# Layer normalisations and the tail of the routing, moved from VectorE to GpSimd in the second loop of a small transformer tower

## The chip, the cores and the metric

One core of one Trainium2 chip runs the whole program. The metric is device time in microseconds from launch to end, the median of the runs. A profile is one separate execution, recorded by the hardware profiler; its span runs from the first to the last instruction. The engines are TensorE (PE, its weight loads PEld), VectorE (DVE), ScalarE (ACT), GpSimd (POOL) and SyncE (SP), which here only issues DMAs. Each engine runs its own instructions in order, and semaphores connect them.

## The reference

128 images of 128 tokens pass through a tower of five blocks, in float32. The first two (a convolutional tokenizer, and an attention with a distance effect) are the first loop of the kernel. The last three, each `h = h + block(layernorm(h))`, are its second loop:

```
h = h + moe(layernorm(h))        # router: top 2 of 8 experts; out = tokens + sum of weight * expert
h = h + window_attn(layernorm(h))  # 4 heads, window of 16 keys, rotary, RMS norm of q, k, v
h = h + routed_ffn(layernorm(h))   # one of 16 weight sets per image, plus a shared one, 2 layers

# moe, the routing:
logits = tokens @ router_w.T
rw, re = top_k(softmax(logits), 2);  rw = rw / rw.sum()
combine[token, re] = rw
out = tokens + sum_e combine[:, e] * (gelu(tokens @ w1[e] + b1[e]) @ w2[e] + b2[e])
```

The normalised tokens are `(h - mean) * rstd` for each token; the two weights of the routing are `w1 = 1 / (1 + e)` and `w2 = w1 * e` with `e = exp(second logit - first logit)`.

## The kernel before

The second loop (`layer_stage`) works on pairs of images: 64 pairs, [128 partitions, 2, 64] values a pair, all of them already in SBUF (`h_all`). It is a software pipeline of depth 12. What is called a body here is one call of `body(t, par, live)` on each engine: in body t the engine works on pair t for the first stage, on pair t-1 for the next, and so on to pair t-12 for the last. `each_pair` (L51) writes 20 bodies out straight, then runs a hardware loop with four bodies in each pass (44 bodies, 11 passes), then writes out 12 more to empty the pipeline. The order of the instructions within a body is written out by hand on each engine, and so is each wait: `after(engine, semaphore, count)`. On TensorE `freed` adds a wait for the last reader of the PSUM bank that a product will overwrite (banks M0, M1, Q0, S, Tb are shared by several stages).

The stages, by their names in the code:

- MoE (`m_`): VectorE copies the pair (L1000, `hcur`), takes statistics (L1011, L1016), ScalarE makes `rstd` with Ln and Exp (L1255, L1257), VectorE normalises into `tok` (L1098). TensorE turns it (L1357), ScalarE copies (L1252), TensorE gives the logits (L1388). VectorE finds the two largest (L1135, L1180 to L1187), ScalarE takes the exponential `e12` (L1224), VectorE writes the mask `eq` (L1110), `den` and its reciprocal `w1` (L1145).
- The tail of the routing, on VectorE: `w2` (L1148), the mask times the weights (L1159, two), their sum into columns 96 to 103 of `tok` (L1164), and that sum split into three parts of bfloat16 size: copy to bfloat16 (L1167), rest (L1170), copy (L1173), rest (L1176, semaphore `m_s2`). Each waits for the one before it. TensorE then turns `tok` again (L1305, which waits for `m_s2`), ScalarE copies it (L1204, L1205), TensorE makes the expert products (L1375), ScalarE the Gelu between two table loads (L1265, L1267), TensorE the spread weights (L1299), VectorE their product (L1006), TensorE the second expert products (L1323, L1325), and VectorE adds (L1036, `hA`).
- Windowed attention (`w_`): statistics (L1040, L1045), `rstd` (L1241, L1243), normalisation into `x` (L1105), then q, k, v (L1312), RMS norm (L1213, L1031, L1228, L1051), rotary (L1060, L1078, L1079, L1091), scores (L1368), softmax (L1083, L1087, L1261, L1117, L1125, L1140), values (L1345, L1350), rotation back (L1067), output (L1382), sum (L1122, `hB`).
- Routed layers (`r_`): statistics (L1021, L1026), `rstd` (L1248), normalisation into `rx_` (L1131), turn (L1412), copy (L1281, `rxT`), three layers (L1330, L1394, L1429 with ScalarE's L1238, L1271, L1217: H1, H2, H3), output (L1399), sum (L1154, `fin`), which SyncE stores.

GpSimd has four instructions in a body: the routed weights plus the shared ones (L977, `weff`), `hA` plus a bias (L981, `hAb`), `hB` plus a bias (L985, `hBb`) and the first residual (L989, `hres`). SyncE fetches the routed weights of pair t-8 and stores the result of pair t-12.

Of the kernel before, what the change touches and what calls it, by code (L numbers as in the profile page):

```python
# [25 lines left out]
NEXP = 8  # L26
# [791 lines left out]
def layer_stage(st, c):  # L818
# [20 lines left out]
    eq, part = sb("eq", [128, 2, 2, 2, NEXP]), sb("part", [128, 2, 2, 2, NEXP], BF16)  # L839
    G = sb("G", [128, 2, NP, 2 * T])  # L840
# [38 lines left out]
    with ExitStack() as first:  # L879
# [14 lines left out]
        with nc.Block() as block:  # L894
# [16 lines left out]
            def _(dve):  # L911
# [24 lines left out]
                dve.wait_ge(zeroed, 4)  # L936
# [12 lines left out]
    with nc.Block() as block:  # L949
        @block.sync  # L950
        def _(sp):
            sp.wait_ge(ready, 1)

            def body(t, par, live):
                if live(8):
                    after(sp, s["r_weff"], t - 9)
                    n = sp.value_load(rx[0:1, bass.ds(t - 8, 1)], min_val=0, max_val=NRT)
                    sp.dma_start(wsel[:, (par - 8) % 2].rearrange("p l n -> p (l n)"), a["r_wr"][bass.ds(n, 1)].rearrange("e p n -> (e p) n")).then_inc(w_loaded[(par - 8) % 2], 16)
                if live(12):
                    after(sp, s["r_fin"], t - 11)  # L960
                    for g in range(2):
                        sp.dma_start(out[bass.ds(2 * (t - 12) + g, 1)].rearrange("b (s t) d -> t (b s) d", s=2),
                                     fin[64 * g:64 * g + 64, (par - 12) % 4]).then_inc(stored[(par - 12) % 4], 16)
            each_pair(sp, 12, body, 4, 20)
            for k in range(4):
                sp.wait_ge(stored[k], 32 * PAIRS // 4)

        @block.gpsimd
        def _(pool):
            pool.wait_ge(ready, 1)  # L970

            def body(t, par, live):
                if live(10):
                    after(pool, s["r_H3"], t - 11)
                    after(pool, s["r_l2"], t - 11)
                    after(pool, w_loaded[(par - 10) % 2], loads(t - 10, (par - 10) % 2))
                    pool.tensor_tensor(weff[:, (par - 10) % 2], wsel[:, (par - 10) % 2], ws[:], ALU.add).then_inc(s["r_weff"], 1)  # L977
                if live(5):
                    after(pool, s["m_h"], t - 4)
                    after(pool, s["w_h"], t - 8)  # L980
                    pool.tensor_tensor(hAb[:, (par - 5) % 4], hA[:, (par - 5) % 4], wbias[:].unsqueeze(1).to_broadcast([128, 2, D]), ALU.add).then_inc(s["w_b"], 1)  # L981
                if live(8):
                    after(pool, s["w_h"], t - 7)
                    after(pool, s["r_fin"], t - 11)
                    pool.tensor_tensor(hBb[:, (par - 8) % 4], hB[:, (par - 8) % 4], bo[:].unsqueeze(1).to_broadcast([128, 2, D]), ALU.add).then_inc(s["r_b"], 1)  # L985
# [4 lines left out]
            each_pair(pool, 10, body, 4, 20)  # L990

        @block.vector
        def _(dve):
# [3 lines left out]
            def body(t, par, live):  # L997
                if live(0):
                    after(dve, s["m_res"], t - 1)
                    dve.tensor_copy(hcur[:, par % 2], h_all[:, bass.ds(t, 1)].rearrange("p u s d -> p (u s) d")).then_inc(s["m_copy"], 1)  # L1000
                if live(5):
                    after(dve, s["m_cb"], t - 4)
                    after(dve, s["m_gelu"], t - 4)
                    for k in range(2):
                        g = G[:, (par - 5) % 2, 2 * k:2 * k + 2].rearrange("p e n -> p (e n)")
                        i = dve.tensor_tensor(g, g, psum[:, 2 + k], ALU.mult)  # L1006
# [11 lines left out]
                if live(9):  # L1018
                    after(dve, s["w_h"], t - 8)
                    for k in range(2):  # L1020
                        i = dve.bn_stats(stats[:, 2, k], hB[:, (par - 9) % 4][:, k])  # L1021
                    i.then_inc(s["r_stats"], 1)
                    dve.wait_ge(ready, 1)
                    after(dve, s["r_stats"], t - 8)
                    for k in range(2):
                        i = dve.bn_aggr(mv[:, 2, (par - 9) % 2, k], stats[:, 2, k])  # L1026
                    i.then_inc(s["r_var"], 1)
                if live(6):
                    after(dve, s["w_sq"], t - 5)
                    after(dve, s["w_rn"], t - 7)  # L1030
                    dve.tensor_reduce(ms[:, (par - 6) % 2], sq[:].rearrange("p k (g c) -> p (k g) c", c=C1), AX_X, ALU.add).then_inc(s["w_ms"], 1)  # L1031
                if live(5):
                    after(dve, s["m_down"], t - 4)
                    after(dve, s["m_res"], t - 4)
                    after(dve, s["w_b"], t - 8)
                    dve.tensor_tensor(hA[:, (par - 5) % 4], M0[:, 0:128].rearrange("p (s d) -> p s d", s=2), hres[:, (par - 5) % 4], ALU.add).then_inc(s["m_h"], 1)  # L1036
                if live(5):
                    after(dve, s["m_h"], t - 4)
                    for k in range(2):
                        i = dve.bn_stats(stats[:, 1, k], hA[:, (par - 5) % 4][:, k])  # L1040
                    i.then_inc(s["w_stats"], 1)
                    dve.wait_ge(ready, 1)
                    after(dve, s["w_stats"], t - 4)
                    for k in range(2):
                        i = dve.bn_aggr(mv[:, 1, (par - 5) % 2, k], stats[:, 1, k])  # L1045
                    i.then_inc(s["w_var"], 1)
                if live(6):
                    after(dve, s["w_rn"], t - 5)
                    for k in range(2):
                        vk = qkv[:, (par - 6) % 4, k].rearrange("p (g c) -> p g c", g=NG)  # L1050
                        i = dve.tensor_tensor(vk, vk, rn[:, (par - 6) % 2, NG * k:NG * k + NG].unsqueeze(2).to_broadcast([128, NG, C1]), ALU.mult)  # L1051
                    i.then_inc(s["w_n"], 1)
                if live(6):
                    after(dve, s["w_n"], t - 5)
                    for k in range(2):
                        g = slice(NG * k, NG * k + NG)
                        v = qkv[:, (par - 6) % 4, k].rearrange("p (g c) -> p g c", g=NG)
                        x1, x2 = v[:, :, C1 - ROT:C1:2], v[:, :, C1 - ROT + 1:C1:2]
                        for n, xn in enumerate((x1, x2, x1, x2)):
                            i = dve.tensor_tensor(rt[:, n, g], xn, rope[:, n, g], ALU.mult)  # L1060
                    i.then_inc(s["w_p"], 1)
                if live(8):
                    after(dve, s["w_pv"], t - 7)
                    after(dve, s["w_out"], t - 8)
                    for n in range(2):
                        for g in range(2):
                            i = dve.tensor_tensor(OR[:, n, :, :, g].rearrange("p h k t -> p k h t"), psum[:, 2 + g, 0:256].rearrange("p (k h t) -> p k h t", k=2, h=2),  # L1067
                                                  orot[:, n].unsqueeze(2).to_broadcast([128, 2, 2, HALF]), ALU.mult)
                    i.then_inc(s["w_ab"], 1)
                if live(3):  # L1070
                    after(dve, s["m_idx"], t - 2)
                    dve.tensor_copy(fi[:, (par - 3) % 2], i8[:, (par - 3) % 2]).then_inc(s["m_fi"], 1)
# [8 lines left out]
                if live(7):  # L1081
                    after(dve, s["w_s"], t - 6)
                    dve.tensor_reduce(mx[:], S[:, 0:NBLK * KW].rearrange("p (n k) -> p n k", n=NBLK), AX_X, ALU.max).then_inc(s["w_mx"], 1)  # L1083
                if live(7):
                    after(dve, s["w_mx"], t - 6)
                    after(dve, s["w_e"], t - 7)
                    dve.tensor_tensor(P0[:], S[:, 0:NBLK * KW].rearrange("p (n k) -> p n k", n=NBLK), mx[:].unsqueeze(2).to_broadcast([128, NBLK, KW]), ALU.subtract).then_inc(s["w_sub"], 1)  # L1087
                if live(6):
                    for k in range(2):
                        vk = qkv[:, (par - 6) % 4, k].rearrange("p (g c) -> p g c", g=NG)[:, :, 0:C1 - ROT]  # L1090
                        i = dve.tensor_tensor(vk, vk, wn[:].rearrange("p (g c) -> p g c", g=NG)[:, :, 0:C1 - ROT], ALU.mult)  # L1091
# [464 lines left out]
```

## Time and profile before

| | |
|---|---|
| median of 3 runs | 3285.11 us (3276.07 to 3290.09) |
| profiled execution, its own time | 3279.78 us |
| its span | 3278.0 us |
| TensorE busy | 3045.7 us (93%) |
| VectorE busy | 2641.6 us (81%) |
| ScalarE busy | 1909.0 us (58%) |
| GpSimd busy | 354.0 us (11%), 476 instructions |

The first loop ends near 2065 us of the span, the second loop's setup near 2088; bodies 0 to 19 start from there to 2359, the hardware loop's last body starts at 3126, and the rest empties the pipeline. Shares of the whole span mix these parts, so the rows below are of stretches within the second loop. In a row of the timeline the first number is the start in the span, the second how long the instruction or the group of equal ones took; [..] is idle time of the engine before it and what ended it. "ly_" is the prefix of the second loop's tiles, "ta_" of the first loop's.

### The profile page before, as it was taken

The numbers are of one execution on the slowest core, as the hardware profiler recorded it, in microseconds if no ns is written. First come the engines' busy times: TensorE is split into PE (matmuls) and PEld (weight loads), VectorE is DVE, ScalarE is ACT, GpSimd is POOL, SyncE is SP. The second block draws the span as 40 slices with busy tenths as digits, with TensorE's granted clock in tenths as the row PEclk, the third lists the DMA queues.
The fourth block names the chain that finished last, engine by engine and source line by source line (L and its number), as shares of the span: only waits on it lengthen the run. The fifth ranks groups of instructions, "written<-read, shape, count | busy, mean of one in ns | idle before, by whom it ended". The sixth has DMA issues, their size and how long they took to land. (4 is left out here: it accounts for less than half of the span.)

```text
span 3278.0 us, 69180 instructions
## 1 busy us (share of the span) xinstructions
PE 3045.7 (93%) x23314; PEld 2465.9 (75%) x23378; DVE 2641.6 (81%) x9063; ACT 1909.0 (58%) x4229; POOL 354.0 (11%) x476
## 2 busy tenths in 40 slices
PE   5999999999999999999999997589999999899997
PEld 4788888888788888888888875467777777777775
DVE  3788888888888888888888876389988888888885
ACT  1465655665665565565565565256666666666664
POOL 1011111011011111111111111001111111111110
PEclk9999999999999999999999986589999999999998
DMA  2000000000000000000000000100000000000000
GB/s 83 9 8 8 9 7 8 9 9 6 9 9 6 9 9 6 9 9 6 9 9 6 6 1 0 35 5 11 14 13 11 12 13 11 12 11 12 11 13 17
DMA packets 51660, 37.64 MB, mean 11 GB/s; under 512 B 23430, under 2 KB 50119, under 8 KB 51208
## 3 DMA queue, kind: packets, MB, share of 16 engines
q1 hardware_dynamic: 51336, 33.63, 3.9%
q8 instruction: 166, 2.72, 0.3%
q14 instruction: 158, 1.29, 0.1%
HBM read 29.41 MB, written 4.19 MB: 10 GB/s over the span
## 5 line engine op out<-in xcount | busy, mean ns | idle before, releaser
L357 POOL TENSOR_TENSOR ta_Dd<-ta_Dd,ta_rT 128x512 f32<-128x512 f32 (+1 forms) x128 | 185.3, 1469 | 677.2 <-DVE ta_Dd L469 677.2
L733 PE MATMUL psum<-ta_cin,ta_w 128*128 128x384 f32 x640 | 220.4, 490 | 10.7 <-DVE ta_cin L403 10.2
L453 DVE TENSOR_TENSOR_SCAN ta_R<-ta_cont,ta_E 128x1536 f32<-128x1536 f32 x64 | 214.4, 3350 | 0.3 <-ACT ta_E L605 0.3
L812 PE MATMUL psum<-ta_KT,ta_QT 128*64 128x256 f32 (+1 forms) x1024 | 182.4, 499 | 0.0
L1375 PE MATMUL psum<-ly_tokT,ly_w 128*128 128x256 f32 x512 | 132.9, 405 | 51.7 <-DVE ly_OR L1067 51.7
L754 PE MATMUL psum<-ta_cin,ta_w 128*128 128x256 f32 x640 | 179.4, 435 | 0.0
L733 PEld LDWEIGHTS psum<-ta_cin,ta_w 128*128 128x128 f32 x640 | 116.6, 190 | 82.0 <-issue 12.2
L396 DVE TENSOR_REDUCE ta_mx<-ta_Ss 128x8 f32<-128x512 f32 (+1 forms) x128 | 115.8, 947 | 53.8 <-ACT ta_Ss L565 53.8
L784 PEld LDWEIGHTS psum<-ta_cin,ta_w 128*128 128x128 f32 x1280 | 155.2, 193 | 3.4
L784 PE MATMUL psum<-ta_cin,ta_w 128*128 128x128 f32 x1280 | 155.4, 276 | 0.0
L798 PEld LDWEIGHTS psum<-ta_cin,ta_w 128*128 128x128 f32 x1280 | 153.0, 191 | 3.2
L754 PEld LDWEIGHTS psum<-ta_cin,ta_w 128*128 128x128 f32 x640 | 136.3, 220 | 24.7
L693 PE MATMUL psum<-ta_cin,ta_w 128*128 128x256 f32 x640 | 151.1, 382 | 3.2 <-DVE ta_cin L537 3.2
L798 PE MATMUL psum<-ta_cin,ta_w 128*128 128x128 f32 x1280 | 153.4, 274 | 0.0
L644 ACT ACTIVATE ta_KT<-psum 32x512 f32<-32x512 f32 x256 | 149.4, 584 | 6.5 <-PE psum L778 4.2
L1325 PE MATMUL psum<-ly_w,ly_G 128*128 128x64 f32 x1024 | 151.8, 297 | 0.0
L352 POOL TENSOR_TENSOR h_all<-ta_hcur,ta_unit 128x128 f32 (+1 forms) x64 | 29.0, 454 | 1117.3 <-DVE ta_hcur L414 1117.3
L702 PE MATMUL psum<-ta_cin,ta_w 128*128 128x256 f32 x640 | 149.6, 379 | 0.0
L764 PE MATMUL psum<-ta_cin,ta_w 128*128 128x256 f32 x640 | 149.5, 379 | 0.0
L1375 PEld LDWEIGHTS psum<-ly_tokT,ly_w 128*128 128x128 f32 x512 | 96.5, 198 | 68.5 <-issue 56.3
L1325 PEld LDWEIGHTS psum<-ly_w,ly_G 128*128 128x128 f32 x1024 | 140.8, 213 | 0.0
L1261 ACT ACTIVATE ly_P<-ly_P 128x384 f32<-128x384 f32 x64 | 33.6, 525 | 176.7 <-DVE ly_P L1087 176.7
(293 smaller groups left out, 8202.6 us busy)
## 6 DMA issues: line engine op xcount, KB each, us to landing
ta_xin<-in_x_dram SPq DMA_DIRECT2D x64, 192.0 KB, 2.5
ly_wsel<-in_r_wr_dram SPq DMA_DIRECT2D x64, 129.0 KB, 2.1
out_dram<-ly_fin SPq DMA_DIRECT2D x128, 32.0 KB, 2.0
ta_w<-in_w_dram SPq DMA_DIRECT2D x1, 1280.0 KB
ta_w<-in_w_dram SPq DMA_DIRECT2D x1, 960.0 KB
ta_posg<-in_c_pos_dram SPq DMA_DIRECT2D x1, 768.0 KB
ta_cont<-in_c_cont_dram SPq DMA_DIRECT2D x1, 768.0 KB
ta_w<-in_w_dram SPq DMA_DIRECT2D x1, 640.0 KB
```

The costliest lines, as they stand in the source:

```text
L357: i = pool.tensor_tensor(e, e, spread(rT[:, (par - 4) % 2, 8 * k:8 * k + 8], n), ALU.mult)
L453: dve.tensor_tensor_scan(R[:, 0:SA][:, ::-1], cont[:, ::-1], E1[:, ::-1], 0.0, ALU.mult, ALU.add).then_inc(s["scanned"], 1)
L693: i = pe.matmul(c2, w2[:, kh * 2 + 0], cin2[:, (par - 1) % 2, 0:2, :, kh:kh + J], start=kh == 0, stop=False)
L702: i = pe.matmul(c2, w2[:, kh * 2 + 1], cin2[:, (par - 1) % 2, 1:3, :, kh:kh + J], start=False, stop=kh == 4)
L733: i = pe.matmul(c1, w1[:, kh * 3 + 1], cin1[:, par % 2, 0:3, :, kh:kh + J], start=kh == 0, stop=False)
L754: i = pe.matmul(c1[:, 1:3], w1[:, kh * 3 + 0], cin1[:, par % 2, 0:2, :, kh:kh + J], start=False, stop=False)
L764: i = pe.matmul(c1[:, 0:2], w1[:, kh * 3 + 2], cin1[:, par % 2, 1:3, :, kh:kh + J], start=False, stop=kh == 4)
L784: i = pe.matmul(c3[:, 0], w3[:, kh * 2 + kw, 0:128], cin3[:, (par - 1) % 2, kw, :, kh:kh + J], start=n == 0, stop=n == len(taps2) - 1)
L798: i = pe.matmul(c3[:, 1], w3[:, kh * 2 + kw, 128:256], cin3[:, (par - 1) % 2, kw, :, kh:kh + J], start=n == 0, stop=n == len(taps2) - 1)
L812: i = pe.matmul(S[64 * g:64 * g + 64, base:base + 4 * n], QT[:, f, T * g + HALF * k:T * g + HALF * k + HALF], KT[:, f, :, T * g:T * g + n] ...
L1325: i = pe.matmul(M0[:, 64 * k:64 * k + 64], G[:, (par - 5) % 2, e, n], w2[:, e], start=False, stop=e == NP - 1)
L1375: i = pe.matmul(psum[:, 2 + e // 2, 256 * (e % 2):256 * (e % 2) + 256], w1[:, e], tokT[:, (par - 4) % 2], start=True, stop=True)
```

## The change

The first loop is as before. In the second loop:

- The three normalisations (`tok`, `x`, `rx_`; two instructions each, one per half of the pair) go from VectorE to GpSimd, as `tensor_scalar` with the mean and `rstd` as per-partition operands.
- The tail of the routing goes from VectorE to GpSimd: eight `tensor_tensor` instructions. The two copies to bfloat16 become products with a tile of ones, `unit`, which a memset in the setup fills.
- The order of the instructions is written anew on TensorE, VectorE, ScalarE and GpSimd, and the pipeline has depth 11: most stages come one body earlier than before. 16 bodies are written out ahead of the hardware loop, which then has 48 bodies in 12 passes, and 11 after it. SyncE fetches weights for pair t-7 and stores pair t-11.
- Waits are added where GpSimd now reads or writes: VectorE's L1000 also waits for `m_x`, its L1036 for `w_x`, its L1122 for `r_x`, its `eq` for `m_s2`, ScalarE's `e12` for `m_s2`.

GpSimd's new body, in its order:

```diff
+    unit = sb("unit", [128, 2, NEXP])
+                pool.memset(unit[:], 1.0).then_inc(zeroed, 1)
...
                 if live(1):    # hres, as before
...
+                if live(6):    # hAb
...
+                if live(0):
+                    after(pool, s["m_wt"], t - 3)
+                    counted(pool, m_x_n, ready, s["m_var"], s["m_rstd"])
+                    for k in range(2):
+                        i = pool.tensor_scalar(tok[:, par, k, 0:D], hcur[:, par % 2][:, k], mv[:, 0, par % 2, k, 0:1], rstd[:, 0, par % 2, k:k + 1], ALU.subtract, ALU.mult)
+                    i.then_inc(s["m_x"], 1)
+                if live(9):
+                    after(pool, s["r_xt"], t - 9)
+                    counted(pool, r_x_n, ready, s["r_var"], s["r_rstd"])
...
+                        i = pool.tensor_scalar(rx_[:, k, 0:D], hB[:, (par - 9) % 4][:, k], mv[:, 2, (par - 9) % 2, k, 0:1], rstd[:, 2, (par - 9) % 2, k:k + 1], ALU.subtract, ALU.mult)
...
+                if live(9):    # weff: waits for r_H3, r_l2 of pair t-11 and for the load
...
+                if live(4):
+                    after(pool, s["w_xt"], t - 4)
+                    counted(pool, w_x_n, ready, s["w_var"], s["w_rstd"])
...
+                        i = pool.tensor_scalar(x[:, k, 0:D], hA[:, (par - 4) % 4][:, k], mv[:, 1, (par - 4) % 2, k, 0:1], rstd[:, 1, (par - 4) % 2, k:k + 1], ALU.subtract, ALU.mult)
...
+                if live(10):    # hBb
...
+                if live(2):
+                    after(pool, s["m_w1"], t - 1)
+                    after(pool, s["m_eq"], t - 1)
+                    after(pool, s["m_xt"], t - 1)
+                    w2, e = w12[:, (par - 2) % 2, 1], eq[:, (par - 2) % 2]
+                    pool.tensor_tensor(w2, w12[:, (par - 2) % 2, 0], e12[:, (par - 2) % 2], ALU.mult).then_inc(s["m_w2"], 1)
+                    pool.tensor_tensor(e[:, 0], e[:, 0], w12[:, (par - 2) % 2, 0].unsqueeze(2).to_broadcast([128, 2, NEXP]), ALU.mult)
+                    after(pool, s["m_w2"], t - 1)
+                    pool.tensor_tensor(e[:, 1], e[:, 1], w2.unsqueeze(2).to_broadcast([128, 2, NEXP]), ALU.mult).then_inc(s["m_c"], 1)
+                    after(pool, s["m_c"], t - 1)
+                    pool.tensor_tensor(tok[:, (par - 2) % 4, :, 96:104], e[:, 0], e[:, 1], ALU.add).then_inc(s["m_cw"], 1)
+                    after(pool, s["m_cw"], t - 1)
+                    pool.tensor_tensor(part[:, (par - 2) % 2, 0], tok[:, (par - 2) % 4, :, 96:104], unit[:], ALU.mult).then_inc(s["m_p1"], 1)
...
+            each_pair(pool, 10, body, 4, 16)
```

The new orders, by the lines of before (where an instruction moved, its old line):

```
TensorE: L1345/L1350, L1312, L1305, L1299, L1382, L1375, L1323/L1325, L1429, L1394, L1412,
         L1406, L1337, L1330, L1388, L1424, L1399, L1363/L1368, L1317, L1418, L1357
VectorE: L1000, L1067, L1087, L1180, L1006, L1011/L1016, L1031, L1078/L1079, L1117, L1051,
         L1185/L1187, L1125, L1036, L1122, L1140/L1142, L1040/L1045, L1060, L1072, L1021/L1026,
         L1135, L1154, L1114, L1110, L1145, L1083, L1091
ScalarE: L1252, L1209, L1204/L1205, L1213, L1246/L1248, L1255/L1257, L1261, L1228/L1230,
         L1265 (with both table loads), L1217, L1271, L1281, L1276, L1234, L1238, L1224,
         L1241/L1243, L1199, L1220, L1285
GpSimd:  L989, L981, L1098, L1131, L977, L1105, L985, L1148, L1159 (two), L1164, L1167, L1170,
         L1173, L1176
```

## Rows read from the trace of the kernel before

**Rows 1.** Table by stretch: busy us and instructions by engine, clock, DMA share, GB/s.

```profile
core 0: us, PE busy (x) PEld busy (x) DVE busy (x) ACT busy (x) POOL busy (x), PEclk, DMA share, GB/s
2250.00:2500.00 250.00, 227.59 (x2131) 184.41 (x2131) 223.72 (x1066) 168.60 (x421) 29.03 (x58) 0.99 0.06 13
```

**Rows 2.** Chain of work that ended last, one body: start, us, engine and line.

```profile
2533.85 0.30 DVE ly_fin L1154
2534.28 0.41 PE psum L1418 x2
...
2540.73 0.30 DVE ly_hA L1036
...
2550.63 0.30 DVE ly_fin L1154
```

**Rows 3.** Timeline of GpSimd: start, us, line, operation, out<-in.

```profile
2534.28 0.46 POOL L985 TENSOR_TENSOR ly_hBb<-ly_hB,ly_bo 128x128 f32<-128x128 f32 x1 [9.51 <-DVE ly_fin L1154]
2534.70 0.46 POOL L989 TENSOR_TENSOR ly_hres<-ly_hcur,ly_tok 128x128 f32<-128x128 f32 x1
...
2567.72 0.45 POOL L985 TENSOR_TENSOR ly_hBb<-ly_hB,ly_bo 128x128 f32<-128x128 f32 x1 [9.51 <-DVE ly_fin L1154]
```

**Rows 4.** Timeline of TensorE.

```profile
2535.69 0.60 PE L1299 MATMUL psum<-ly_tokb,ly_selb 128*128 128x256 bf16 x4
...
2536.43 1.55 PE L1312 MATMUL psum<-ly_wqkv,ly_xT 64*128 64x384 f32 x4
...
2545.22 1.97 PE L1375 MATMUL psum<-ly_tokT,ly_w 128*128 128x256 f32 x8 [0.99 <-DVE ly_OR L1067]
...
2548.75 0.56 PE L1388 MATMUL psum<-ly_router,ly_mxT 128*128 128x8 f32 x4
```

**Rows 5.** The instructions of L1000 in the hardware loop, and idle time before them.

```profile
L1000 DVE COPY ly_hcur<-h_all x24: 206/208/228, 2376.0 to 2786.8; 128x128 f32 x24
...
  issue: 16.2, 6
```

**Rows 6.** Timeline of VectorE.

```profile
2529.82 0.81 DVE L1091 TENSOR_TENSOR ly_qkv<-ly_qkv,ly_wn 128x288 f32<-128x288 f32 x2
2530.55 0.53 DVE L1098 TENSOR_SCALAR ly_tok<-ly_hcur,ly_mv,ly_rstd 128x64 f32<-128x64 f32 x2
...
2531.45 0.25 DVE L1110 TENSOR_TENSOR ly_eq<-ly_iota,ly_fi 128x16 f32<-128x16 f32 x2
...
2534.05 0.25 DVE L1159 TENSOR_TENSOR ly_eq<-ly_eq,ly_w 128x16 f32<-128x16 f32 x2
2534.34 0.43 DVE L1164 TENSOR_TENSOR ly_tok<-ly_eq 128x16 f32<-128x16 f32 x1
...
2535.64 0.17 DVE L1176 TENSOR_TENSOR ly_tok<-ly_tok,ly_part 128x16 f32<-128x16 f32 x1
```

**Rows 7.** Groups of GpSimd, whole span: busy us, mean ns of one, idle before.

```profile
L357 POOL TENSOR_TENSOR ta_Dd<-ta_Dd,ta_rT 128x512 f32<-128x512 f32 x64 | 66.7, 1042 | 677.2 <-DVE ta_Dd L469 677.2
L977 POOL TENSOR_TENSOR ly_weff<-ly_wsel,ly_ws 128x258 f32<-128x258 f32 x64 | 44.0, 687 | 304.4 <-ACT ly_H L1217 304.4
...
L981 POOL TENSOR_TENSOR ly_hAb<-ly_hA,ly_wbias 128x128 f32<-128x128 f32 x64 | 29.2, 456 | 112.8 <-DVE ly_hA L1036 111.0
```

**Rows 8.** Timeline of GpSimd, setup of the first loop, each memset waiting for the last.

```profile
7.42 0.10 POOL L275 MEMSET ta_R<- 128x1 f32 x1
7.58 0.12 POOL L275 MEMSET ta_mv_t<- 128x32 f32 x1
```

**Rows 9.** Timeline of ScalarE.

```profile
2522.89 0.46 ACT L1217 ACTIVATE ly_H<-psum,ly_weff 128x256 f32<-128x256 f32 x1
...
2525.17 0.38 ACT L1234 ACTIVATE ly_KT<-psum 128x256 f32<-128x256 f32 x1 [0.70 <-PE psum L1337]
...
2526.15 0.19 ACT L1246 ACTIVATE ly_lnv<-ly_mv 128x2 f32<-128x2 f32 x1
...
2530.48 1.28 ACT L1265 ACT_TABLE_LOAD   x1
...
2535.33 0.38 ACT L1285 ACTIVATE ly_xT<-psum 64x256 f32<-64x256 f32 x1
```

More of the change, by code:

```diff
@@ L970, in _ @@
             pool.wait_ge(ready, 1)
+            m_x_n, w_x_n, r_x_n = (counter(pool, n) for n in ("m_x_n", "w_x_n", "r_x_n"))
             def body(t, par, live):
[L973 to L985, printed above, removed]
                 if live(1):
@@ L1037, in body @@
[L1037 to L1069, printed above, removed]
@@ new lines, in body @@
+                if live(1):
+                    after(dve, s["m_lg"], t)
+                    dve.tensor_copy(lg[:, (par - 1) % 2].rearrange("p k e -> p (k e)"), M0[:, 0:16]).then_inc(s["m_lgc"], 1)
+                if live(11):
+                    after(dve, s["r_out"], t - 10)
+                    after(dve, s["r_b"], t - 10)
+                    if not isinstance(t, int) or t - 11 >= 4:
+                        after(dve, stored[(par - 11) % 4], (t - 11 - (par - 11) % 4) * 8)
+                    dve.tensor_tensor(fin[:, (par - 11) % 4], M1[:, 0:128].rearrange("p (s d) -> p s d", s=2), hBb[:, (par - 11) % 4], ALU.add).then_inc(s["r_fin"], 1)
@@ L1191, in _ @@
+            each_pair(dve, 11, body, 4, 16)
         @block.scalar
@@ L1253, in body @@
+                if live(9):
+                    after(act, s["r_var"], t - 8)
+                    act.activation(lnv[:, 2, (par - 9) % 2], mv[:, 2, (par - 9) % 2, :, 1], ACT.Ln, bias=EPS).then_inc(s["r_ln"], 1)
+                    after(act, s["r_ln"], t - 8)
+                    act.activation(rstd[:, 2, (par - 9) % 2], lnv[:, 2, (par - 9) % 2], ACT.Exp, scale=-0.5).then_inc(s["r_rstd"], 1)
                 if live(0):
@@ new lines, in body @@
+                if live(6):
+                    freed(pe, t, (s["w_h"], 8), (s["w_xT"], 5), (s["r_fin"], 12), (s["w_KT"], 7))
+                    for k in range(2):
+                        for j in range(2):
+                            i = pe.matmul(M1[64 * j:64 * j + 64, 128 * k:128 * k + 128], qkv[:, (par - 6) % 4, k, 256:320], ident[:], start=True, stop=True)
+                    i.then_inc(s["w_kt"], 1)
+                if live(9):
+                    after(pe, s["r_xT"], t - 8)
+                    freed(pe, t, (s["r_H3"], 11), (s["w_sub"], 7), (s["r_H1"], 10))
+                    pe.matmul(S[:, 0:256], wi[:], rxT[:], start=True, stop=True).then_inc(s["r_in"], 1)
@@ new lines, in body @@
+                if live(11):
+                    after(pe, s["r_H3"], t - 10)
+                    freed(pe, t, (s["w_KT"], 6), (s["w_h"], 8), (s["w_xT"], 5), (s["r_fin"], 12))
+                    for k in range(2):
+                        i = pe.matmul(M1[:, 64 * k:64 * k + 64], H3[:, 128 * k:128 * k + 128], wo[:], start=True, stop=True)
+                    i.then_inc(s["r_out"], 1)
+                if live(6):
+                    after(pe, s["w_QT"], t - 5)
+                    after(pe, s["w_KT"], t - 5)
+                    freed(pe, t, (s["r_H1"], 9), (s["r_H3"], 11), (s["w_sub"], 7))
```

581 lines of the change are left out of this document (276 added, 305 removed).

## The prediction

> **What bounds the kernel now.** The first loop is untouched, so I start with the table by stretch, for one stretch of the second loop that holds neither its start nor its end: in 250 us TensorE is busy 227.6, VectorE 223.7, ScalarE 168.6 and GpSimd 29.0 [rows 1]. Two engines near 90% and one almost idle: a share of busy time does not say which of the two is the bound. So next the chain of work, for one body (one pass over all pipeline stages; one new pair of images enters), from VectorE's `fin` (L1154) to the next one [rows 2]. It leaves VectorE at 2533.85, runs on TensorE from 2534.28 (L1418) until `hA` (L1036) starts on VectorE at 2540.73, and stays there until `fin` at 2550.63. Of the 16.8 us, 9.9 are VectorE's instructions in their order and 6.9 TensorE's with the hand-over: neither engine alone is the bound, a loop through both is. GpSimd's L985, which `fin` releases, starts at 2534.28 and, two bodies on, at 2567.72 [rows 3]: 16.7 us a body, which I use below. Third, TensorE in order of time: it idles 0.99 us per body ahead of L1375, for VectorE's L1067 [rows 4]. Without that idle time a body is 15.7; below it nothing goes that only relieves VectorE.
>
> Every fourth body ends in the hardware loop's jump. L1000 starts 24 times between 2376.0 and 2786.8, with six idle times "issue" of 16.2 us together [rows 5]; 23 bodies of 16.7 are 384.1, so the 410.8 from first to last hold 26.7 more, 4.45 for each jump: 2.7 of idle time on VectorE and what follows from it.
>
> **The change part by part.** *Taken from VectorE, per body.* Two of the three normalisations take 0.90 us (L1098 at 2530.55 to L1110 at 2531.45), so three take 1.35. The tail from L1159 to the end of L1176 takes 2534.05 to 2535.81, 1.76 [rows 6]. Of the 14.9 us that VectorE is busy per body (223.7/250 of 16.7) 3.1 go and 11.8 remain. The present chain is broken by that and by the new order: between TensorE's L1325 and L1418 VectorE now has `hA`, `hB`, PZ, two statistics, L1060 and `fin`, while L1051, L1067 and L1087 lie elsewhere.
>
> *Added to GpSimd, per body:* six scale-and-shift instructions of 128x64 and eight small two-tensor ones of 2 to 16 elements, beside today's four. The trace has no GpSimd instruction of these forms. Two-tensor ones take 1042 ns at 512 elements and 456 at 128 [rows 7]; their line gives 0.28 us at 16. Ends: 0.10, a memset of one element [rows 8], and 0.456, as much as 128 elements; I take 0.28. Each waits for the one before it: behind a memset of 0.10 us the next, which waited for it, starts 0.16 after that one's start [rows 8], so 0.06 lies between. Eight times 0.34 is 2.72 us for the tail. Half a normalisation has one tensor and two per-partition scalars: ends 0.10 (the memset) and 0.69 (L977 with 258 elements [rows 7]); the nearest is the 0.456 of 128 elements, and I take it whole, as two more operands are read. GpSimd then works some 7 us of a body (6 x 0.456, 8 x 0.28, today's 1.9 from 29.0/250): it is not full.
>
> *A collision of two engines.* L1164 takes 0.43 us and ends at 2534.77, 0.03 after GpSimd's L985 (2534.28 to 2534.74); L1176, of the same shape and with GpSimd idle, takes 0.17 [rows 3, 6]. So a vector instruction with two SBUF inputs waits here until a GpSimd instruction ends: 0.26 us a meeting. The Trainium skill ("SBUF — State Buffer", section "SBUF: two separate sides") says more: the second port pair is an exclusive lock, the engine that starts first holds it for its whole instruction, and either of the two can be the one that waits. This rule speaks against the change, as VectorE's instructions would hold up GpSimd's too; the rows above show one direction only. If the lock held up VectorE alone, the 0.81 of the next paragraph would fall away and the forecast body would be TensorE's 15.7.
>
> *Where the tail meets VectorE.* It starts once VectorE has L1145, late in the body; VectorE then still has L1091, two instructions with two SBUF inputs, 0.81 us together [rows 6]. Ends for GpSimd's wait on them: 0 and 0.81; I take 0.81, since the tail keeps GpSimd busy all through. The tail is then 3.53.
>
> *The chain that may bind next.* GpSimd keeps its own order: `weff`, which waits for ScalarE's H3, then the normalisation `x`, which waits for the Exp of L1243, then `hBb`, then the tail; and TensorE's L1305 waits for the tail early in the next body, with all of TensorE's work queued behind it. Term by term: L1299 and L1305 0.74 (2535.69 to 2536.43), L1375 and L1382 3.53 (2545.22 to 2548.75) [rows 4], 4.27 together. Then ScalarE in its new order, from Gelu to L1243: table load, Gelu, table load, H2, QT, rxT 4.85 (2530.48 to 2535.33); KT, H1 and an Ln/Exp pair 0.98 (2525.17 to 2526.15); H3 0.46; e12 like L1246 0.19 [rows 9]; 6.48. GpSimd: 0.91 for the two halves of `x`, 0.42 for `hBb` (2534.28 to 2534.70, start to start [rows 3]), 3.53 for the tail: 4.86. Three hand-overs of 0.13 (`fin` ends at 2534.15, L1418 starts at 2534.28 [rows 2]): 0.39. Sum 16.0 us, just above TensorE's 15.7. I take 16.0 for the new body.
>
> *Costed at nothing.* `tok` and `rx_` come off GpSimd ahead of `weff`, while TensorE is in L1375 to L1325; it asks for `rx_` after these and for `tok` at the end of its body. If they came late, TensorE would pay the delay in full. hcur, `hA`, `hB`, `eq` and `e12` get waits on GpSimd, all for work begun a body or more before. GpSimd issues no DMA; SP's loads and stores move one body earlier with their stages, and at 13 GB/s [rows 1] they hide behind any body. The memset of `unit` lies in the setup, where VectorE waits for DMAs.
>
> *One body less, one jump more.* 75 bodies instead of 76, and 16 of them ahead of the loop instead of 20: 12 passes, 11 jumps instead of 10, +4.45. The body that goes is one of the thin ones at the ends; between nothing and half of a body of 16.7, I take 4.
>
> *Sum.* 48 bodies (the 44 of the loop and today's last four ahead of it) x (16.0 - 16.7) = -33.6; with +4.45 and -4 it is -33 us. The profiled execution spans 3278.0 and took 3279.8; the changed one would take 3247. It lies 5.3 below the median of the runs, 3285.1, so for the median I forecast 3252.
>
> **The rivals.** *TensorE alone is the bound:* 15.7 us a body. With the tail's instructions at 0.10 it takes 8 x 0.16 + 0.81 = 2.1 and the chain 14.6, so TensorE hides it: 48 x -1.0 + 0.5 = -47.5, 3238. For it: TensorE is at 91% already [rows 1]. Against: nothing shows these forms at their lower end.
>
> *The lock gives everything back:* each of GpSimd's 18 instructions in a body holds VectorE up once, 18 x 0.26 = 4.7; 11.8 and 4.7 are 16.5, and with any gap between VectorE's instructions the old 16.7. No change: 3280 to 3290. For it: L1060 alone offers eight instructions with two SBUF inputs in a body. Against: many of VectorE's instructions read PSUM or a single tensor, and GpSimd works only 7 us of a body. The skill's rule above is this rival's whole mechanism.
>
> *Slower, through the GpSimd chain:* each of the tail's eight costs as much as 128 elements, 0.456 + 0.06. The tail is 4.13 + 0.81 = 4.94 and the chain 17.4; TensorE waits ahead of L1305 in every body: 48 x 0.7 + 0.5 = +34, 3319. It decides from the point where the chain passes 16.7, 0.7 us above the forecast, 0.07 us for each of ten GpSimd instructions. For it: that margin is thin, and the scalar operands are unseen. Against: the line through two sizes.
>
> **How the numbers follow.** Forecast (body 15.8 to 16.4, 3243 to 3271): 0.42. TensorE alone: 0.09. The lock: 0.22. The GpSimd chain: 0.27. A measurement of this kernel can tell about 0.5% (16 us) from no change. Faster by more than that are the first two, less a little at the forecast's upper edge: 0.50; within it 0.23; slower 0.27. The likeliest case's own range is 3243 to 3271. The range for 8 in 10 leaves out the lower half of TensorE alone and the upper part of the slow case, where the scalar operands cost 0.69 as well: 3233 to 3332.
>
> **What would show it.** In the changed profile: bodies 16.0 us apart; VectorE busy near 74% (11.8 of 16.0) in the loop and TensorE near 98%; GpSimd's small instructions near 0.28 us and its scalar ones at or below 0.46; TensorE not waiting ahead of L1305's successor. A wait there that GpSimd ends is the slow rival. Long two-input vector instructions, and TensorE waiting for VectorE, are the lock. I am wrong if ScalarE does not run its new order as summed, or if a jump now stalls GpSimd longer than its slack.

## The result, and the profile after the change

The changed kernel takes 3185.47 us (median of 4 runs, 3180.52 to 3187.84); the kernel before took 3280.59 beside it (4 runs, 3272.70 to 3290.09). The ratio is 0.9707, 95% interval 0.9675 to 0.9739: 2.9% faster, some 95 us. The forecast was 3252 with a range of 3233 to 3332: the sign was right, and the gain is three times the forecast's 33 us.

The profiled execution took 3183.81 us and spans 3182.0, at a mean granted clock of 0.948. Its table by stretch, same stretch and columns as [rows 1]:

```profile
core 0: us, PE busy (x) PEld busy (x) DVE busy (x) ACT busy (x) POOL busy (x), PEclk, DMA share, GB/s
2250.00:2500.00 250.00, 240.52 (x2335) 200.15 (x2334) 199.65 (x927) 180.64 (x453) 129.74 (x283) 0.97 0.06 14
```

TensorE goes from 227.6 to 240.5 of 250 us, VectorE from 223.7 down to 199.7, GpSimd from 29.0 to 129.7. TensorE makes 2335 matmuls where it made 2131, 9.6% more, and so more bodies in the same time.

The bodies are counted by the starts of `hcur` (L1000 before, L1041 after), one for each of 64 bodies t. From t = 16 to t = 63 they took 834.2 us before and 760.0 after, -74.2. Up to t = 16 the second kernel is 2.3 us ahead, and from t = 63 to the end (the drain of the pipeline) it takes 132.2 in place of 151.8, -19.5. The three sum to the 96.0 us by which the two profiled executions differ.

Inside the 47 bodies there are two parts. A straight body, one without a jump in or just ahead of it, takes 15.26 us after and 16.65 before: 47 x -1.39 = -65. What is above 47 straight bodies belongs to the jumps: 51.6 us before (10 jumps), 42.8 after (11). TensorE after, in time order: rows of one straight body, the start of the next, then the three groups behind a jump.

```profile
2582.86 0.60 PE L1323 MATMUL psum<-ly_tokb,ly_selb 128*128 128x256 bf16 x4
2583.30 1.90 PE L1330 MATMUL psum<-ly_mw,ly_OR 128*128 128x64 f32 x16
2585.03 1.95 PE L1336 MATMUL psum<-ly_tokT,ly_w 128*128 128x256 f32 x8
...
2591.59 0.70 PE L1378 MATMUL psum<-ly_rxT,ly_wi 64*128 64x256 f32 x2 [0.27 <-ACT ly_rxT L1249]
...
2597.85 0.44 PE L1316 MATMUL psum<-ident,ly_tok 128*128 128x128 f32 x2
2598.12 0.60 PE L1323 MATMUL psum<-ly_tokb,ly_selb 128*128 128x256 bf16 x4
...
2615.21 1.04 PE L1323 MATMUL psum<-ly_tokb,ly_selb 128*128 128x256 bf16 x4 [1.66 <-DVE ly_OR L1047]
2616.04 3.52 PE L1330 MATMUL psum<-ly_mw,ly_OR 128*128 128x64 f32 x16
2619.34 3.04 PE L1336 MATMUL psum<-ly_tokT,ly_w 128*128 128x256 f32 x8
```

The 0.99 us of [rows 4] ahead of the expert products (L1375, now L1336) is gone; 0.27 us for ScalarE's rxT is the only idle time left in a straight body. The wait for rxT closes a ring, a chain of waits that comes back to its start one body later. VectorE's product (L1064) waits for TensorE's L1323, and ScalarE's L1219 for the statistics that VectorE takes behind it:

```profile
2583.50 1.28 DVE L1064 TENSOR_TENSOR ly_G<-ly_G,psum 128x512 f32<-128x512 f32 x2 [0.24 <-PE psum L1323]
2585.43 0.20 ACT L1219 ACTIVATE ly_lnv<-ly_mv 128x2 f32<-128x2 f32 x1 [0.32 <-DVE ly_mv L1074]
```

From there ScalarE works without a gap, through two table loads, up to rxT, for which TensorE's L1378 waits; and TensorE works without a gap from L1378 to the next body's L1323. VectorE's part is 1.93 us, ScalarE's 6.16, TensorE's 7.17: 15.26. The trace has every link of it; no run shortens one. Behind a jump TensorE idles 1.66 us, and L1330 and L1336 then take 3.52 and 3.04 us in place of 1.90 and 1.95. In order of cost, that answers where the time went: straight bodies, the drain, the jumps.

GpSimd's timeline after (columns as in [rows 3]), with the instructions that the prediction had to price unseen:

```profile
2587.30 1.77 POOL L994 TENSOR_SCALAR ly_rx_<-ly_hB,ly_mv,ly_rstd 128x64 f32<-128x64 f32 x2
...
2593.42 1.16 POOL L1005 TENSOR_SCALAR ly_x<-ly_hA,ly_mv,ly_rstd 128x64 f32<-128x64 f32 x2 [1.72 <-ACT ly_rstd L1271]
...
2594.95 0.19 POOL L1016 TENSOR_TENSOR ly_w<-ly_w,ly_e 128x2 f32<-128x2 f32 x1
...
2595.56 0.43 POOL L1021 TENSOR_TENSOR ly_tok<-ly_eq 128x16 f32<-128x16 f32 x1
...
2597.06 0.22 POOL L1029 TENSOR_TENSOR ly_tok<-ly_tok,ly_part 128x16 f32<-128x16 f32 x1
```

The tail takes 2.33 us (2594.95 to 2597.28), and TensorE's L1316 starts 0.57 us after it. The view of waits has one more sign that this is close: over 42 bodies TensorE's weight loads for L1316 waited for the tail, half a microsecond each (22.9 us, 2360 to 3050).

### The profile page after: what moved, and what is told of

The parts are those of the page before. It is cut to its first block and busy times, and to the rows that moved or that the text cites. A ratio compares the mean times of both kernels' runs of the same rounds, so it can differ in the third digit from the quotient of the medians.

```text
span 3182.0 us, 69453 instructions
## 1 busy us (share of the span) xinstructions
PE 3006.6 (94%) x23314; PEld 2457.1 (77%) x23378; DVE 2469.4 (78%) x8167; ACT 1912.6 (60%) x4229; POOL 744.1 (23%) x1373
## 5 line engine op out<-in xcount | busy, mean ns | idle before, releaser
L1336 PE MATMUL psum<-ly_tokT,ly_w 128*128 128x256 f32 x512 | 145.7, 435 | 6.6 <-DVE ly_G L1064 5.9
L1330 PE MATMUL psum<-ly_mw,ly_OR 128*128 128x64 f32 x1024 | 135.1, 290 | 4.6 <-DVE ly_OR L1047 4.6
L1345 PE MATMUL psum<-ly_w,ly_G 128*128 128x64 f32 x1024 | 138.3, 279 | 0.0
L1330 PEld LDWEIGHTS psum<-ly_mw,ly_OR 128*128 128x128 f32 x1024 | 132.4, 209 | 6.5 <-DVE ly_OR L1047 5.7
L988 POOL TENSOR_SCALAR ly_tok<-ly_hcur,ly_mv,ly_rstd 128x64 f32<-128x64 f32 x128 | 79.2, 629 | 242.7 <-ACT ly_rstd L1221 242.7
```

Of the source, the lines that this page charges most:

```text
L1330: i = pe.matmul(M1[:, 64 * k:64 * k + 64], OR[:, n // 2, n % 2, k].rearrange("p g t -> p (g t)"), mw[:, n // 2, n % 2], start=n == 0, stop ...
```

## The experiments

Each result below gives the straight body, read from the starts of `hcur`, and the ratio to the kernel before with its interval.

**Is it the order or the moves? The new order with the moved work back on VectorE.** Three kernels: all of it back, the norms only, the tail only. The core of the edits, on the changed kernel:

```
-  pool.tensor_scalar(tok..., ALU.subtract, ALU.mult)     (and x, rx_)
+  dve.tensor_scalar(...)      # behind L1086, L1090 and L1178
-  pool.tensor_tensor(w2, ...) ... (the eight of the tail)
+  dve.tensor_tensor(w2, ...) ...   # at the end of VectorE's body
```

> The new order, with every moved instruction back on VectorE (the three norms at the places where GpSimd ran them, the tail at the end of VectorE's body). Theory A, the gain needs VectorE's relief and the new order together, because TensorE at 15.26 us a body leaves VectorE only 3.1 us of slack (80% busy): VectorE then has about 15.3 us of work and some 1.3 us of waits for TensorE, a body of 16.3 to 16.8, 3235 to 3285 us. Rival B, the order alone makes the gain: 3180 to 3200. Rival C, the moves alone make it, the order is indifferent: 3270 to 3290.

> The new order with the three norms back on VectorE (1.35 us a body there), the tail on GpSimd. Theory A: VectorE's 12.2 + 1.35 us still fit into 15.26 with its waits, 3180 to 3210. Rival B (order alone): 3180 to 3195. Rival C (moves alone, in proportion to the work moved): 3215 to 3240.

> The new order with the tail back on VectorE (1.76 us a body) at the end of its body, the norms on GpSimd. Theory A: the tail ends up to 0.6 us later than GpSimd ended it, and TensorE's transposes of the tokens wait for it: a body of 15.3 to 15.9, 3185 to 3220. Rival B: 3180 to 3195. Rival C: 3225 to 3250.

All back: 3282.85 us, ratio 1.0008 (0.9988 to 1.0028), straight body 16.44. Norms back: 3184.18, 0.9708 (0.9673 to 0.9744), straight body 15.26 to 15.34. Tail back: 3380.85, 1.0292 (1.0257 to 1.0327), straight body 18.0 to 19.6. So in the new order the norms' move is worth nothing and the tail's makes the gain, and the new order with the tail at the end of VectorE's body gains nothing; another place for it on VectorE was not tried. Theory A held for the first two: the first excludes that the order alone makes the gain, the second that the gain follows the amount of work moved. The third was a miss of every theory. VectorE's timeline with all back:

```profile
2546.87 0.82 DVE L1169 TENSOR_TENSOR ly_qkv<-ly_qkv,ly_wn 128x288 f32<-128x288 f32 x2
2547.60 0.15 DVE L1176 TENSOR_TENSOR ly_w<-ly_w,ly_e 128x2 f32<-128x2 f32 x1
...
2549.02 0.23 DVE L1004 COPY ly_hcur<-h_all 128x128 f32 x1
2549.16 1.41 DVE L1010 TENSOR_TENSOR ly_OR<-psum,ly_orot 128x256 f32<-128x256 f32 x4
```

TensorE's, in the same body:

```profile
2549.30 0.44 PE L1319 MATMUL psum<-ident,ly_tok 128*128 128x128 f32 x2
2550.71 0.60 PE L1326 MATMUL psum<-ly_tokb,ly_selb 128*128 128x256 bf16 x4 [0.98 <-DVE ly_OR L1010]
```

Here VectorE's tail stands ahead of `OR`, and TensorE's L1326 waits for `OR`. The tail's 1.42 us (2547.60 to 2549.02) are more than TensorE's 0.98 of idle time: without it `OR` would be there before L1319 ends. That is what GpSimd takes over. TensorE with the tail alone back:

```profile
2511.01 0.60 PE L1323 MATMUL psum<-ly_tokb,ly_selb 128*128 128x256 bf16 x4 [1.21 <-DVE ly_OR L1028]
2511.45 3.37 PE L1330 MATMUL psum<-ly_mw,ly_OR 128*128 128x64 f32 x16
2514.61 3.73 PE L1336 MATMUL psum<-ly_tokT,ly_w 128*128 128x256 f32 x8
```

The same idle place, 1.21 us in place of 0.98, and the next two groups take 3.25 us more than the 1.90 and 1.95 that they take elsewhere; from 2512 to 2518 the granted clock was 0.50 (1.2 GHz), from 2522 to 2528 1.00 (2.4 GHz). The difference of 0.2 us is that of one VectorE instruction, L1166 (L1169 above), 1.02 us in place of 0.82, during which GpSimd runs `hAb`.

**Does that idle time halve the clock?** On the kernel with the tail back, TensorE repeats two transposes ahead of that wait:

```
-  for k in range(2): i = pe.transpose(M0[...], tok[:, (par - 3) % 4, k], ident[:])
+  for k in (0, 1, 0, 1): ...
```

> The kernel with the tail back on VectorE, and more work: TensorE makes the two transposes of the tokens ahead of its wait for OR twice (0.44 us a body added, the output the same). In the run without it TensorE idled 1.21 us there, and the granted clock was 0.50 in the 7 us behind, where two groups took 3.37 and 3.73 us in place of 1.90 and 1.95. If that halved clock follows from the idle time, the added work shortens the idle time to about 0.8 us, the groups go back to 1.90 and 1.95, and the body falls from 19.6 to 16.4 or 16.9: 3240 to 3290 us. If the groups are slow for another cause: 28 us more, 3400 to 3415.

3297.98 us, 1.0045 (1.0026 to 1.0063) against 1.0292: with more work, 83 us faster. The straight body is 16.66, and the groups are back:

```profile
2573.80 0.60 PE L1323 MATMUL psum<-ly_tokb,ly_selb 128*128 128x256 bf16 x4 [1.00 <-DVE ly_OR L1028]
2574.23 1.90 PE L1330 MATMUL psum<-ly_mw,ly_OR 128*128 128x64 f32 x16
```

So of the 2.7 to 4.4 us by which a straight body is longer than the changed kernel's 15.26, the clock makes 1.3 to 3.0; of the 195 us between the two medians the repeats give back 83. They shorten the idle time and add work at once, and which of the two keeps the clock is not told apart. The time landed 8 us above the expected band, as the two bodies at each jump stayed at 19.2 to 20.8 us.

**The moves alone, in the order of before.** On the kernel before, norms and tail go to GpSimd; the other engines keep their order. Two places for the tail on GpSimd: behind `hBb` and `hres`, then ahead of `hBb`.

```
 weff, hAb                          weff, hAb
+tok, x, rx_ norms                 +tok norm
 hBb, hres                          hres
+tail                              +x, rx_ norms, tail
                                    hBb
```

> The order of before on TensorE, VectorE and ScalarE, with the norms and the tail moved to GpSimd in place. Theory A: the chain from fin over hA to fin gets shorter by VectorE's part of the tail, but TensorE keeps its old order with the waits that this holds, a body of 15.7 to 16.3 and the longer drain: 3230 to 3262. Rival B (the order makes it): 3270 to 3295. Rival C (the moves make it): 3180 to 3200.

> The order of before with norms and tail moved to GpSimd in place, as in the earlier run of the moves alone, but on GpSimd hres directly behind the tokens' norm and the tail ahead of hBb, so that the tail no longer waits for fin. If before's straight body is set by the ring OR, TensorE, ScalarE's qkv and sq, VectorE's L1031 to L1067, which holds no moved instruction: straight bodies of 16.65 as before, and VectorE's slack takes up a part of the jumps: 3225 to 3270 us. If relieving VectorE shortens the straight bodies: 3215 or less. If GpSimd's chain sets the body here too: 17 us and more, 3290 or more.

The first: 3299.05 us, 1.0050 (1.0032 to 1.0069), straight body 17.6; it missed all three bands. On its GpSimd `hBb`, which stands ahead of the tail, waits for `fin`:

```profile
2264.10 0.46 POOL L1006 TENSOR_TENSOR ly_hBb<-ly_hB,ly_bo 128x128 f32<-128x128 f32 x1 [5.40 <-DVE ly_fin L1175]
```

TensorE behind it:

```profile
2267.02 0.44 PE L1304 MATMUL psum<-ident,ly_tok 128*128 128x128 f32 x2 [0.57 <-POOL ly_tok L1029]
```

The tail behind `hBb` waits for `fin` and holds TensorE up: the slow rival's chain, with its body of 17.4, but without the new order. The second, which removes that wait: 3278.79 us, 0.9979 (0.9963 to 0.9994), straight body 16.6 to 17.3. That is above its band too. A part of the reason is in rows of the same time. VectorE's L1103:

```profile
2268.25 1.45 DVE L1103 TENSOR_TENSOR ly_rt<-ly_qkv,ly_rope 128x48 f32<-128x48 f32 x8
```

GpSimd's norm, and `hres` behind it:

```profile
2267.05 1.63 POOL L989 TENSOR_SCALAR ly_tok<-ly_hcur,ly_mv,ly_rstd 128x64 f32<-128x64 f32 x2
2268.76 0.46 POOL L994 TENSOR_TENSOR ly_hres<-ly_hcur,ly_tok 128x128 f32<-128x128 f32 x1
```

Undisturbed, L1103 and the norm take 1.04 and 1.16 us. The norm runs while VectorE is in L1094 and the start of L1103. VectorE loses most of its 0.41 us to `hres`: one of the eight instructions of L1103 takes 0.46 us, from 2268.82 to 2269.28, and `hres` runs from 2268.76 to 2269.22. These 0.41 us lie in the chain that sets the body (below); the rest of the 0.6 us by which the body grew was not separated.

**What sets the body of before?** The chain of waits in bodies ahead of the hardware loop, where there is no jump (start, us, engine, line):

```profile
2267.40 1.97 PE psum L1375 x8
...
2273.76 0.63 PE psum L1424 x4
...
2275.47 1.50 PE psum L1312 x4
2276.97 0.02 issue
2276.99 0.82 ACT ly_qkv L1209
2277.81 0.02 issue
2277.84 0.85 ACT ly_sq L1213
2278.69 0.02 issue
2278.71 0.06 DVE ly_ms L1031
...
2284.06 1.97 PE psum L1375 x8
```

It is a ring of 16.66 us: TensorE 9.57, ScalarE 1.70 (the copy of qkv and its square), VectorE 5.22 (L1031 to L1067), three hand-overs. Neither a norm nor the tail is in it. But TensorE's 9.57 hold 0.13 us of idle time ahead of L1424, which in the code waits for ScalarE's H2 (L1271, here from 2273.14 to 2273.61). So a second ring is at least as long: it goes on from L1067 over VectorE's L1072 to L1087 and ScalarE's Exp, Gelu with its two table loads, and H2 to L1424, and from there on it is the first one. It holds no norm and no tail either. (Without the hardware loop the chain of waits takes a third way, over the norms and `fin` to L1418, also within 0.02 us of the body; the first run below shows that this one does not set it.) Two runs test this: VectorE relieved without any move, then four of the eight instructions of L1060, which is in the ring, left out as well.

```
-  for k in range(2): i = dve.tensor_scalar(tok...[128x64])   (and x, rx_)
+  for k in range(1): i = dve.tensor_scalar(tok...[128x1])
-  (the last seven of the tail)
+  dve.tensor_copy(tok[..., 96:104], eq[:, (par - 3) % 2, 0])
second run, also: L1060's loop over k, in the hardware loop
-  for k in range(2):
+  for k in range(1):
```

> The order of before, nothing moved, but VectorE relieved: each of the three norms is cut to one column of one half, and the tail to one small copy, so the weights of the routing and most normalised values are left out; VectorE loses about 2.7 us a body. It asks for the floor of before's order when VectorE is fast. If the floor of the prediction holds (TensorE at 15.7 us a body in its order): 48 x -1.0, 3230 to 3245. If before's TensorE holds more than its 0.99 us of idle time that VectorE's relief sets free: a body of 15.2 to 15.5, 3200 to 3228. If the loop only goes to another pair of engines, as where the moves alone were made: 3260 to 3285.

> The order of before with VectorE relieved as in the earlier run (norms cut to one column, tail to one copy), and in the hardware loop also four of the eight instructions of L1060 left out (half of the rotation, 0.48 us a body by their starts). In that run the body stayed at 16.66 us although VectorE was relieved, and its chain runs ScalarE H2, TensorE L1407 to L1295, ScalarE qkv and sq, VectorE L1031 to L1087 with L1060 among them, ScalarE Exp, Gelu and H2 again. If that ring sets the body, 0.48 us out of it shortens the body by as much, to 16.2: 44 x -0.48 = -21 us, 3205 to 3212. If the body is set elsewhere: no change, 3222 to 3236.

The first: 3229.27 us, 0.9835 (0.9808 to 0.9861), but the straight body is 16.66 as before. In the profiled execution (3205 us, below the median) the jumps cost 2.8 us over the 47 bodies in place of 51.6, and the bodies ahead of t = 16 took 20 us less, in a second loop that began 4 us earlier. So the median lies beside the band of the 15.7 floor by accident; the bodies contradict it. The second: 3200.53, 0.9741 (0.9723 to 0.9758), 5 us below its band; straight body 16.18, 0.48 us less, as much as was left out of the ring. Both rings hold L1060, so the shorter body alone does not tell them apart. TensorE's wait for H2 does; the row of the first run, 2360 to 3050 (us, times, longest), L1407 being L1424 of before:

```profile
PE psum L1407 <- ACT ly_H L1254: 12.8, 41, 0.4
```

It is there in the second run too (13.1 us, 42 times), and ahead of L1423 with the moves made early (18.6 us, 32 times, up to 0.6, 2330 to 3000). So what sets the old order's body is the ring through ScalarE's H2; the one over L1375 has some slack.

**How close is GpSimd's tail?** Six small instructions more, ahead of the tail of the changed kernel:

```
+  for k in range(6): pool.tensor_tensor(idle[:, k], unit[:], unit[:], ALU.mult)
```

> The changed kernel with six more small instructions on GpSimd (16 elements, about 0.2 us each, 1.2 to 1.5 us a body) ahead of the tail. If the tail is only just in time (TensorE's weight load for the tokens waits up to 0.5 us for it already): a body of 16.2 to 16.8, 3230 to 3290 us, and 3380 or more if TensorE's idle time then halves its clock. If GpSimd, busy 52% in the loop, has slack there: 3180 to 3195.

3228.37 us, 0.9827 (0.9801 to 0.9853), just under the band of "only just in time"; straight body 15.88. The six take 1.46 us from their start to the tail's, and the body grows by 0.62. Of the 0.84 taken up, 0.30 is the tail itself (2.03 us here, 2.33 before, as it no longer meets VectorE's L1185); the other 0.54 is GpSimd's slack, and agrees with the 0.57 read above. The view of waits, 2360 to 2960 (us, times, longest):

```profile
PE psum L1318 <- POOL ly_tok L1031: 19.2, 35, 0.6
```

**The jumps.** Six kernels: the changed one with 16 bodies in a pass in place of 4; with the two transposes three times in the body behind each jump; the same with 8 bodies in a pass; the same with 4 and the norms on VectorE; and both kernels with the second loop written out.

```
-  each_pair(eng, 11, body, 4, 16)
+  each_pair(eng, 11, body, 16, 16)     (or 8, 16; or 4, 64: no loop)
-  for k in range(2): i = pe.transpose(M0[...], tok..., ident[:])
+  for k in (0, 1) * (3 if par == 0 and not isinstance(t, int) else 1): ...
```

> The changed kernel with sixteen bodies in a pass of the hardware loop in place of four: 3 passes in place of 12, 9 jumps fewer. At 4.5 us a jump that is -40: 3140 to 3150. If the jump's time comes from fetching instructions that the longer pass has to fetch as well: 3175 to 3200.

> The changed kernel, and in the body behind each jump of the hardware loop TensorE makes its two transposes of the tokens three times (0.9 us more of the same work, 12 times in all, in a place where it idled 1.66 us ahead of L1323 and was then granted a clock of 0.50 for some 6 us). If the idle time behind the jump is what halves the clock, L1330 and L1336 behind a jump go back from 3.5 and 3.0 us to 1.90 and 1.95, and the time falls by 12 x 2 to 3 us: 3148 to 3163. If the clock falls at a jump for another reason: 3183 to 3192.

> Eight bodies in a pass of the loop in place of four (6 passes in place of 12), with TensorE's repeated transposes behind each jump. If a jump then costs TensorE no more than with four bodies: 6 x 3.6 us less than the changed kernel, and 6 x 2 to 3 for the clock: 3148 to 3155. If TensorE stalls at the longer jump itself, as with sixteen bodies (3.81 us of idle time on TensorE, 8 to 10 us a jump): 3160 to 3175.

> The new order with the norms on VectorE, only the tail on GpSimd, and TensorE's repeated transposes behind each jump. With the norms on either engine the time was the same (3184 and 3185), so this should be the same as the kernel with the repeats and all moves, 3145 to 3163. If VectorE, 88% busy, has less slack to take up a jump: 3165 to 3180.

> The changed kernel with its second loop written out (64 bodies with no hardware loop, so no jump). If the jumps cost what lies above the straight bodies, every body from the 17th on is 15.26 us: 47 x 15.26 = 717 in place of 760 us, 3138 to 3148. If instructions can't be fetched as fast as they run without a loop: 3185 or more.

> The kernel before with its second loop written out, no jump. With straight bodies of 16.65: 47 x 16.65 = 783 in place of 834 us, 3228 to 3236, so that the change without any jump is worth 47 x -1.39 and the drain, about -85 to -90 us. If the order of before itself settles at another length without jumps: 3200 to 3220 (15.9 to 16.3 a body).

| kernel | us | ratio, interval | t = 16 to 63, us |
|---|---|---|---|
| changed | 3185.47 | 0.9707 (0.9675 to 0.9739) | 760.0 |
| 16 bodies in a pass | 3161.50 | 0.9632 (0.9607 to 0.9656) | 735.2 |
| 4, repeats behind the jump | 3172.31 | 0.9653 (0.9633 to 0.9673) | 740.4 |
| 8, repeats behind the jump | 3185.57 | 0.9692 (0.9675 to 0.9709) | 757.9 |
| 4, repeats, norms on VectorE | 3169.32 | 0.9634 (0.9613 to 0.9655) | 738.6 |
| changed, no loop | 3145.43 | 0.9584 (0.9557 to 0.9611) | 717.4 |
| before, no loop | 3241.90 | 0.9879 (0.9849 to 0.9910) | 783.8 |

Without the loop every body takes 15.26 (after) and, on average, 16.68 (before): the 11 and 10 jumps cost 42.6 and 50.4 us, 3.9 and 5.0 each. The change without any jump is worth 3241.90 - 3145.43 = 96.5 us, the same as with them; its gain does not hang on the jumps. The changed version without a loop is the fastest of the study and in its band; the other one lies 6 us above its own. Longer passes have fewer jumps, but dearer ones: 18 us for 2 with sixteen bodies, 40.5 for 5 with eight, where TensorE stalls at its own jump, here with sixteen:

```profile
2540.40 1.13 PE L1297 MATMUL psum<-ly_PT,ly_qkv 64*64 64x128 f32 x16 [3.81 <-issue]
```

Repeats behind the jump keep the clock at ten of the eleven jumps with 4 bodies a pass, and take 20 us off the 47 bodies:

```profile
2612.66 0.61 PE L1323 MATMUL psum<-ly_tokb,ly_selb 128*128 128x256 bf16 x4 [1.31 <-DVE ly_OR L1047]
2613.11 1.90 PE L1330 MATMUL psum<-ly_mw,ly_OR 128*128 128x64 f32 x16
```

The median fell by 13 us only, less than expected: three of the changed kernel's eleven jumps had not lost the clock anyway (their next body took 15.12 us, the others' 16.4 to 18.0). With the norms back on VectorE as well it is the same within the intervals. The sixteen bodies landed between their two bands and the eight above both: a longer jump costs more than either theory had.

## Why the prediction was wrong, step by step

- **What bounds the kernel: this step failed.** It read "a loop through both", from `fin` over `hA` back to `fin`, out of a body right behind a jump [rows 2, 5], where VectorE is catching up. Bodies without a jump are set by the ring shown above: TensorE's L1424 to L1312, ScalarE's qkv and its square, VectorE's L1031 to L1087, ScalarE's Exp, Gelu and H2. Relieving VectorE by nearly all that the change moves left 16.66 as it was.
- **"Below 15.7 nothing goes that only relieves VectorE": wrong twice.** VectorE's relief alone does not get the old order below 16.65, and the new order goes to 15.26. Subtracting the idle time of [rows 4] took everything else in TensorE's body as fixed, and [rows 4] are of a body that had not settled behind a jump. In a straight body of before TensorE idles 1.12 us ahead of L1375, not 0.99, and 0.14 and 0.13 ahead of L1418 and L1424: 16.66 less these is 15.27. In the new order all three are gone. Its 15.26 hold 0.27 of idle time of its own, so TensorE's work is packed tighter there by as much; why was not separated.
- **The new body at 16.0 us through GpSimd: wrong by 0.74, in the size of its terms.** The chain summed there came to 14.69: TensorE 4.39 for 4.27, from its L1336 to GpSimd's `x` 6.44 for 6.87, GpSimd 3.86 for 4.86. With 0.57 of slack that is 15.26. The tail was put at 3.53 and measured 2.33: its small instructions take 0.19 to 0.22 us, not 0.28, and the collision cost two of them some 0.2 and 0.1 (L1021 0.43, L1023 0.31), not 0.81. The norms' halves were put at 0.456 and take 0.58 undisturbed, which adds 0.25 for `x`; the 0.91 in the mean for `rx_` lie ahead of `weff`, where nobody waits. The chain is there, just in time for L1305's successor, but it does not bind: it has half a microsecond of slack. So the rival "TensorE alone", given 0.09, comes nearest to what happened, at 15.26 and not at 15.7; TensorE still waits 0.27 us a body for ScalarE's rxT, in the ring named in the section on the result.
- **What VectorE loses, 3.1 us a body:** 11.8 us were to remain; 199.65/250 of 15.26 is 12.2. The amount was right, but only the tail's part mattered: it stood in the new order's way to `OR`. That neither the order nor the moves gain anything to speak of without the other was not seen. That the sign came out right owes something to luck: the two chains that the forecast compares are not the rings that set the two bodies.
- **The lock:** it appears, and in both directions, as the Trainium skill has it ("SBUF — State Buffer", section "SBUF: two separate sides"). These runs agree: the rows above with 1.45 for 1.04 on VectorE and 1.63 for 1.16 on GpSimd. For the moves in the old order (0.9979) the rival "the lock" describes a part, 0.41 of the 0.6 us by which the straight body grew. In the new order the same instructions (L1143) take 1.45 as well, against `weff`; the body is 15.26 all the same, with the norms on either engine, so there the collisions cost nothing that shows.
- **One body fewer, 4 us: the term was mis-sized.** The drain fell by 19.5. From the start of t = 63 it is 13 bodies of 11.7 us before (151.8/13) and 12 of 11.0 after (132.2/12). It belongs to the new order: 137 us with all work back on VectorE, 154 and 161 with the moves in the old order.
- **One jump more, +4.45:** the jumps together fell by 8.8, as each costs 3.9 in place of 5.2.
- **The sum.** Forecast: -33.6 + 4.45 - 4. Measured in the same terms: -65 for the straight bodies, -9 for the jumps, -19.5 for the drain, -2 for the fill. The range's lower edge, the TensorE floor, was taken for a bound when it was a reading of one order.

## What to carry to other kernels

Read the body's chain where the loop is undisturbed (here the bodies written out ahead of the hardware loop), and ask of each moved instruction whether it is in that ring: work outside it is free where it is. A chain that a profile prints can have a near twin: look at which engine still waits where the two part. A floor read as "busy engine less its idle time" holds for one order of that engine only. An offload and a new order were each worth nothing here and 3% together; try them apart before giving either the credit.

## What was not expected of the hardware

- **Short idle times can halve TensorE's clock, and length alone does not decide.** The granted clock fell to about 0.50 (1.2 GHz) behind 1.21 and 1.66 us of idle time, for some 6 us in the rows shown. Behind 0.98, 1.00 and 1.12 us the groups kept their lengths, and so they did behind 1.31 us after six transposes, behind 1.37 us in the relieved kernel (L1358, 1.97 us) and behind 1.57 us with the moves made early (L1374, 1.97 us). At the changed kernel's own jumps, with no work added, 1.56, 1.70 and 1.79 us kept them and 1.58 and 1.59 did not; with the six instructions more on GpSimd 1.02 us was enough to lose them. Repeating useless transposes ahead of such a wait made one kernel 83 us and another 13 us faster.
- **A longer pass makes a jump dearer:** 3.9 us with four bodies, about 8 to 9 with eight and sixteen. The Trainium skill ("Runtime: NRT & Kernel Launch", section "Instruction fetch mechanics") says that a taken branch can force a fetch before execution goes on, and that kernels prefer full unrolling for it. The run without a loop agrees: it is 40 us faster. That a fetch is what a jump costs here, no run shows.
- **GpSimd's scale-and-shift with two per-partition scalars on 128x64 takes 0.58 us undisturbed,** more than its two-tensor add of 128x128 (0.45).
